# The last sequence mixes for k first, with r's parts and ReLU's result in buffers of their own, and every engine's order is written anew

## The chip, the cores and the metric

The kernel runs on the 8 cores of one Trainium2 chip; each core works on 4 of the 32 sequences and none talks to another. The metric is the device time of the slowest core in microseconds (us). The engines of a core are TensorE (PE in the profile), VectorE (DVE), ScalarE (ACT), GpSimd (POOL) and SyncE (SP), which here only issues DMAs. Each runs its own list of instructions in order and waits on semaphores.

## What is computed

Per sequence of 512 tokens with 256 channels, in float32:

```python
h = embedding(ids)                       # three tables, each with a projection to 256 channels
h = h + attention(layernorm(h))          # 16 heads of 16, rotary, causal
x = layernorm(h)
x_prev = shift(x, 1)                     # zero row first
xr = mu_r * x + (1 - mu_r) * x_prev
xk = mu_k * x + (1 - mu_k) * x_prev
r = sigmoid(xr @ W_r)
k = square(relu(xk @ W_k))
h = h + r * (k @ W_v)
```

## The kernel before

Every engine has a list in `ORDER`, written out as units `step.key`; a letter behind `@` in TensorE's list is the PSUM slot (A, B, C or L) that takes the result. For most steps the key is the sequence 0 to 3; for the attention steps it is the group 0 to 15, four groups of four heads to a sequence. A slot must be read out before TensorE writes it again.

The steps that the prediction speaks of:

- Start: `idx` turns the token ids into table rows (L869 to L874, VectorE); `gather` fetches embedding rows by an indirect DMA of GpSimd (L1020); `loadqkv` waits for the second gather of sequence 0 and then loads the attention weights. `qset` and `kset` clear the stacks `qs` (GpSimd, L1024) and `ks` (VectorE, L896). `neg` (L343) writes a constant row into `ks`. `sh`, `sl` on SyncE and `th`, `tl` on ScalarE copy the rotated queries and keys, split in a high and a low part, from `qk_hi`, `qk_lo` into the stacks (L315). For the first sequence all of these wait for `qset` and `kset`.
- Before attention: `E` transposes embeddings, `h` multiplies by the table projections, `s1`, `p1`, `n1` are the layer norm (statistics on VectorE, reciprocal root on GpSimd, result on either), `x` the transposes of it, `R`, `I`, `v` the projections, `add` the rotary sums (L781, L782), `hi`, `lo` the split, `hb` the sum of h and a bias (L1050, GpSimd).
- Attention: `M` score tiles for the row maxima (read by VectorE, L853 and L857), `T` the transpose of the maxima, `U` scores again for exp (ScalarE, L651), `D` the causal mask (GpSimd, L1012), `V` the product with v, `y` its read-out, `Y` and `Z` transposes that the last sequence uses.
- After attention, half by half (u is 0 or 1): `p` is the output projection, `s2`, `p2`, `n2` the second norm, `z` its transposes, `mix` the difference to the shifted tokens (L796), `mm` the four multiply-adds that make xr and xk, per 128 channels (L980). Each of r, k and a (a is the squared ReLU) is then split into a high part (`rh`, `kh`, `ah`, ScalarE, L725) and a low part (`rl`, `kl`, `al`, L828), because a product is made of three (high by high, low by high, high by low): 12 matmuls to a unit `r`, `k` or `o`. ScalarE reads out `r` with tanh (L747) and `k` with ReLU (L732); `sq` is the square (L804 on VectorE or GpSimd, L753 on ScalarE); `o` is read out times the gate (L988), and `f` adds the residual (L820).

Sequence 3 has buffers of its own (`own(b)` is 1): they lie in tensors of the attention that are free by then. In the kernel before, its r, k and a share one high buffer (`qk_hi[:, 0]`) and one low buffer (`qk_lo[:, 0]`), so `kh` waits until `r`'s matmuls have read them, and `ah` until `k`'s have. ReLU writes over xr:

```python
if name != "r" or n == 0:
    act.wait_ge(filled, place({"r": "p", "k": "r", "a": "k"}[name] + str(u), b))
whole = mix_k[n] if name == "k" else mix_r[n]
...
act.wait_ge(lo_done[n]["r"][u], turn(b) + 1)
```

The units of `ORDER` can be placed on any engine that can do them: `add`, `lo`, `mix`, `rl`, `kl`, `al`, `sq`, `f` on VectorE or GpSimd, `n` and `sq` on ScalarE or VectorE too. `fill` is a few matmuls of zeros whose result nobody reads.

## Time and profile before

| | before |
|---|---|
| median of 3 runs | 277.93 us (276.36 to 279.73) |
| the profiled execution, its own time | 275.67 us |
| its span, slowest core (7) | 273.9 us |
| PE busy | 249.6 us (91%), 2026 matmuls |
| DVE busy | 218.0 us (80%) |
| ACT busy | 167.5 us (61%) |
| POOL busy | 162.6 us (59%) |
| chain that ended last, by engine | PE 58%, DVE 13%, SP's queue 10%, DMA 8%, issue 4%, ACT 3%, POOL 2% |

The span runs from the first to the last instruction of the slowest core; the profiled execution's own time is 1.8 us longer. All rows are of core 7 unless they say otherwise. Busy shares are means over stages that have different limits, so the stretches of the rows below say more than the table. A timeline row has the start, the length, the engine and line, what is written from what, and in brackets the idle time before it and what ended that. Where instructions of one group overlap, the length is of all of them together.

### The profile page before, as it was taken

Reading aid. Unit: us, or ns where it says so; the run is one execution under the profiler, and the core shown is the slowest. Engines: PE = TensorE matmul, PEld = TensorE weight load, DVE = VectorE, ACT = ScalarE, POOL = GpSimd, SP = SyncE. Lnnn points to the kernel's source line nnn. Section 1 sums busy time; section 2 is a strip of 40 time slices with the busy share of each in tenths; the row PEclk is TensorE's granted clock in tenths of the full one; section 3 lists DMA queues with packets and bytes.
Section 4 is the critical chain, followed back from the end, with each engine's and each line's share of the span. In section 5 each row is a group of like instructions: output and inputs, shape, how many; then the busy total and the mean of one; then the engine's idle time right before and its main releaser. Section 6 shows DMA issues by size and latency. Waiting matters only on the chain.

```text
span 273.9 us, 5983 instructions; the slowest of 8 cores (269.0 to 273.9 us)
## 1 busy us (share of the span) xinstructions
PE 249.6 (91%) x2026; PEld 169.7 (62%) x2026; DVE 218.0 (80%) x550; ACT 167.5 (61%) x262; POOL 162.6 (59%) x208
## 2 busy tenths in 40 slices
PE   8658999969999899898999998999999999968895
PEld 3447787647545446466666765666457767438894
DVE  6733676999899988889798588888995897467976
ACT  1253445236896555584869757448897778764780
POOL 7635675567764164453799514887995495757300
PEclk9995999999999979999999999999999999999999
DMA  2685065062145135114410442443144212000013
GB/s 72 164 269 149 12 183 139 2 187 75 37 120 162 33 103 159 44 37 116 139 24 23 128 131 51 146 127 109 27 134 116 51 43 80 5 1 0 2 38 115
DMA packets 19667, 24.34 MB, mean 89 GB/s; under 512 B 6853, under 2 KB 11030, under 8 KB 19638
## 3 DMA queue, kind: packets, MB, share of 16 engines
q1 hardware_dynamic: 17910, 19.65, 25.2%
q0 software_dynamic: 768, 2.75, 3.6%
q10 hardware_dynamic: 960, 1.57, 2.0%
q8 instruction: 16, 0.26, 0.4%
q14 instruction: 13, 0.11, 0.1%
HBM read 7.18 MB, written 2.20 MB: 34 GB/s over the span
## 4 chain that ended last, share of the span: by engine, by line
PE 58%; DVE 13%; SPq 10%; DMA 8%; issue 4%; ACT 3%; POOL 2%; POOLq 0%; ACTq 0%
PE ps_pv L463 12%; PE ps_L L573 5%; SPq L315 5%; PE ps_L L518 4%; PE ps_C L432 3%; DMA bqk<-in_b_qk 3%; DMA qs<-maxT 3%; PE ps_C L449 3%; PE ps_B L449 2%; PE ps_A L449 2%; SPq L373 2%; DVE rowmax L853 2%; PE ps_C L496 2%; PE ps_A L496 2%; PE ps_A L432 2%
## 5 line engine op out<-in xcount | busy, mean ns | idle before, releaser
L1012 POOL TENSOR_SCALAR_AFFINE_SELECT probs<-probs 128x512 f32<-128x512 f32 x64 | 40.6, 645 | 50.4 <-ACT probs L651 50.2
L651 ACT ACTIVATE probs<-ps_A 128x1024 f32<-128x1024 f32 (+2 forms) x44 | 38.4, 873 | 12.7 <-PE ps_A L449 12.3
L463 PE MATMUL ps_pv<-probs,vx 128*17 128x128 f32 (+3 forms) x512 | 43.5, 442 | 0.0
L857 DVE CUSTOM_DVE_ANT_0 ps_C<-ps_C,cst 128x512 f32<-128x512 f32 (+1 forms) x54 | 33.5, 662 | 5.2 <-PE ps_C L432 5.2
L857 DVE CUSTOM_DVE_ANT_0 ps_B<-ps_B,cst 128x384 f32<-128x384 f32 (+1 forms) x44 | 26.0, 632 | 2.6 <-PE ps_B L432 2.1
L651 ACT ACTIVATE probs<-ps_B 128x1024 f32<-128x1024 f32 (+2 forms) x25 | 22.1, 884 | 8.7 <-PE ps_B L449 6.9
L651 ACT ACTIVATE probs<-ps_C 128x1024 f32<-128x1024 f32 (+2 forms) x27 | 24.2, 896 | 4.7 <-PE ps_C L449 3.6
L449 PE MATMUL ps_A<-qs,ks 64*128 64x128 f32 (+3 forms) x118 | 19.0, 360 | 1.7 <-ACT probs L651 0.9
L463 PEld LDWEIGHTS ps_pv<-probs,vx 128*17 128x17 f32 x512 | 10.7, 96 | 14.5 <-issue 9.5
L1020 POOL DMA_INDIRECT emb<-in_table,row_id x16 | 16.2, 1010 | 5.0 <-issue 2.6
L857 DVE CUSTOM_DVE_ANT_0 ps_A<-ps_A,cst 128x512 f32<-128x512 f32 (+1 forms) x30 | 18.5, 655 | 0.3 <-PE ps_A L432 0.3
L449 PEld LDWEIGHTS ps_A<-qs,ks 64*128 64x128 f32 x118 | 10.5, 184 | 12.1 <-ACT probs L651 4.1
L432 PE MATMUL ps_C<-ks,qs 62*128 62x512 f32 (+3 forms) x98 | 17.0, 379 | 0.9 <-issue 0.6
L857 DVE DVE_READ_ACCUMULATOR2_ANT rowmax<- 128x1 f32 x128 | 17.8, 139 | 0.0
L788 POOL TENSOR_TENSOR qk_lo<-rot,qk_hi 128x1024 fp32r<-128x1024 f32 x6 | 14.3, 2385 | 5.5 <-ACT qk_hi L700 5.5
L933 DVE SCALAR_TENSOR_TENSOR rot<-ps_L,bqk,rope 128x512 f32<-128x512 f32 x20 | 14.0, 742 | 2.6 <-PE ps_L L518 2.5
L432 PE MATMUL ps_B<-ks,qs 62*128 62x384 f32 (+3 forms) x88 | 14.1, 358 | 0.9 <-DVE maxT L865 0.9
L1050 POOL TENSOR_TENSOR hb<-h,bias_p 128x512 f32<-128x512 f32 x8 | 10.5, 1322 | 5.0 <-DVE bias_p L907 3.8
L449 PE MATMUL ps_C<-qs,ks 64*128 64x512 f32 (+3 forms) x66 | 11.8, 382 | 1.7 <-DVE rowmax L853 0.6
L838 DVE BATCH_NORM_STATS2 ln_stats<-h 128x6 f32<-128x256 f32 x28 | 10.4, 412 | 3.6 <-ACT h L678 3.5
L658 ACT ACTIVATE y_raw<-ps_pv 128x512 f32<-128x512 f32 x16 | 9.6, 597 | 5.7 <-PE ps_pv L463 3.3
L853 DVE TENSOR_REDUCE rowmax<-ps_C 128x4 f32<-128x1024 f32 (+1 forms) x11 | 11.3, 1025 | 1.8 <-PE ps_C L432 1.7
(374 smaller groups left out, 688.2 us busy)
## 6 DMA issues: line engine op xcount, KB each, us to landing
qs<-qk_hi SPq DMA_DIRECT2D x28, 128.0 KB, 2.5
ks<-qk_hi SPq DMA_DIRECT2D x28, 128.0 KB, 2.5
ks<-qk_lo SPq DMA_DIRECT2D x14, 128.0 KB, 2.4
qs<-qk_lo SPq DMA_DIRECT2D x14, 128.0 KB, 2.4
y<-y_raw SPq DMA_DIRECT2D x48, 32.0 KB
inv_rows<-inv_dram SPq DMA_DIRECT2D x12, 128.0 KB
out_h<-gate SPq DMA_DIRECT2D x6, 256.0 KB, 2.4
probs<-in_w_qkv SPq DMA_DIRECT2D x1, 768.0 KB, 6.2
```

Of the source, the lines that this page charges most:

```text
L315: engine.dma_start(stack[2 * k + j:P:8, HG * c:HG * c + HG, :].bitcast(F32), src[R64 * s:R64 * s + R64, c, j, :].bitcast(F32)).then_inc((h ...
L432: mm = pe.matmul(tiles[e][:, j, :], qs[R64 * e:R64 * e + KQK, hp, P * tb:P * tb + P], ks[R64 * e:R64 * e + KQK, hp, 0:width], start=not se ...
L449: mm = pe.matmul(bank(item, key, e)[:, width * j:width * j + width], ks[rows, hp, P * sbk:P * sbk + P], qs[rows, hp, P * sbk:T], start=(j ...
L463: mm = pe.matmul(ps_pv[32 * hd:32 * hd + D + 1, P * sbk:T], vx[par][:, sbk, HG * g + hd, :], probs[sbk][:, hd % 2, hd // 2, :], start=(sbk ...
L573: mm = pe.matmul(bank(item, key)[:, C * j:C * j + C], x[:, k, P * tb:P * tb + P], w[:, k, :], start=(m == 0), stop=(m == len(products) - 1))
L651: act.activation(to, src, ACT.Exp, scale=SCALE).then_inc(emptied[SLOT[item, key]], 1)
L788: engine.tensor_tensor(qk_lo[:, c], rot[0][:], qk_hi[:, c].bitcast(F32), ALU.subtract).then_inc(qk_lo_done, 1)
L853: dve.tensor_reduce(rowmax[:, g % 2, :, :, tb], src, AX.X, ALU.max).then_inc(emptied[SLOT[item, key]], 1)
L857: dve.tensor_tensor_reduce(out=src, in0=src, in1=mask[:, T - width:T], scale=1.0, scalar=LOWEST, op0=ALU.add, op1=ALU.max, accum_out=rowma ...
L933: dve.scalar_tensor_tensor(out=rot[m][:, j, :], in0=bank(item, key), scalar=bqk[:, 2 * c + j:2 * c + j + 1], in1=rope[:, m, :], op0=ALU.ad ...
L1012: pool.affine_select(out=diag, in_=diag, compare_op=ALU.is_ge, fill=0.0, base=0, pattern=[[0, HG], [1, P]], channel_multiplier=-1).then_in ...
L1020: pool.indirect_dma_start(out=emb[:, tb, 0:EW], out_offset=None, in_=table, in_offset=bass.IndirectOffsetOnAxis(ap=row_id[:, TB * b + tb:T ...
```

## The change

Two things change.

First, in the last sequence k goes first. `mm` makes the two halves of xk before those of xr; the high part of k takes the first buffer at once, without a wait for r; r's parts go to `qk_hi[:, 1]` and `qk_lo[:, 1]`; ReLU's result goes to `y`, which is free by then, so that it overwrites nothing of r. `ah` still waits for `k`'s matmuls. Sequences 0 to 2 keep their buffers and their waits.

Second, all five lists are new. The units are the same but for where some of them are placed. Two moves that no rows below show: in TensorE's list `E0.1` and `E2.1` now stand behind `v0.0`, where they stood ahead of it or of `x1.0`; and in ScalarE's list the six first copies into the stacks (`th0.0`, `tl0.0`) now stand together, behind `E1.2` and `E0.2`, and with `n10.1`, `E3.2`, `h0.2`, `v1.0`, `x0.1` and `x1.1` behind them. `add0.1`, `lo1.1` and `add1.2` go from VectorE to GpSimd, `n10.2` from VectorE to ScalarE; at the end `kl1.2`, `rl1.3`, `al1.3` and `f0.3` go from VectorE to GpSimd, `sq0.2` and `sq0.3` from VectorE to ScalarE, and `mix1.3` the other way, from GpSimd to VectorE. The diff, with excerpts of three lists (of SyncE's start, TensorE's end, GpSimd's start) and then all of the code:

```diff
@@ ORDER @@
-        "loadqkv.0 loadrest.0 neg.0 loadrope.0 sh0.0 sl0.0 mh.0 ml.0 sh1.0 sl1.0 mh.1 ml.1 yo.0 mh.2 ml.2 sl0.1 sh0.1 yo.1 "
+        "loadqkv.0 loadrest.0 loadrope.0 neg.0 sl0.0 sh0.0 mh.0 ml.0 sl1.0 sh1.0 mh.1 ml.1 yo.0 mh.2 ml.2 sh0.1 sl0.1 yo.1 "
...
-        "V0.15 Z0.3@C Y.14@B V1.15 V2.15 V3.15 Y.15@C fill0.16@1 fill5.16@1 z1.2@A Z1.3@B p0.3@L p1.3@B r0.2@L r1.2@C z0.3@B "
-        "z1.3@A k0.2@C k1.2@L fill4.16@1 r0.3@B r1.3@C o0.2@A k0.3@L k1.3@A o1.2@B o0.3@C o1.3@L fill2.16@2 fill1.16@3 "
...
+        "Y.14@A Z0.3@C V1.15 V2.15 V3.15 Y.15@A z1.2@B fill2.16@2 Z1.3@C p0.3@C p1.3@B r0.2@A r1.2@L z0.3@C k0.2@L z1.3@B "
+        "k1.2@A r0.3@C k0.3@L o0.2@A k1.3@B o1.2@L o0.3@B r1.3@L o1.3@A fill5.16@1 fill4.16@1 fill0.16@1 fill1.16@3 "
...
-        "qset.0 gather0.0 gather1.0 gather2.0 gather3.0 gather0.1 gather1.1 gather2.1 p10.0 p11.0 gather3.1 gather0.2 hb0.0 "
...
+        "gather0.0 gather1.0 gather2.0 gather3.0 gather0.1 gather1.1 p10.0 gather2.1 gather3.1 p11.0 gather0.2 gather1.2 hb0.0 "
+        "gather3.2 hb1.0 qset.0 hb0.1 hb1.1 gather2.2 p10.1 p11.1 p10.2 wrest.0 lo1.0 gather0.3 add0.1 gather1.3 lo0.1 D0.0 "
@@ -292,6 +291,16 @@
         def turn(b):
 
             return 0 if b == B - 1 else b
+
+        def mix_parts(name, n):
+
+            if name == "r" and n == 1:
+                return qk_hi[:, 1], qk_lo[:, 1]
+            return mix_hi[n], mix_lo[n]
+
+        def relu(n):
+
+            return mix_r[0] if n == 0 else y
 
         def bank(step, key, e=0):
 
@@ -550,8 +559,8 @@
             elif item[0] in "pro":
                 u = int(item[1])
                 n = own(b)
-                a_hi, a_lo, w_hi, w_lo = {"p": (y_hi[n], y_lo[n], wp_hi, wp_lo), "r": (mix_hi[n], mix_lo[n], wr_hi, wr_lo),
-                                          "o": (mix_hi[n], mix_lo[n], wv_hi, wv_lo)}[item[0]]
+                a_hi, a_lo, w_hi, w_lo = {"p": (y_hi[n], y_lo[n], wp_hi, wp_lo), "r": (*mix_parts("r", n), wr_hi, wr_lo),
+                                          "o": (*mix_parts("a", n), wv_hi, wv_lo)}[item[0]]
                 slot_free(pe, item, key)
                 if item[0] == "p":
                     if b == 0:
@@ -715,21 +724,22 @@
                 u, name, n = int(item[2]), item[0], own(b)
                 if name == "a":
                     act.wait_ge(*read_out(f"k{u}", b))
-                elif name == "r":
+                elif name == "rk"[n]:
                     act.wait_ge(mix_step[n], 3 * (2 * turn(b) + u) + 2)
                 else:
                     act.wait_ge(*read_out(f"z{u}", b))
-                if name != "r" or n == 0:
+                if name == "a" or n == 0:
                     act.wait_ge(filled, place({"r": "p", "k": "r", "a": "k"}[name] + str(u), b))
-                whole = mix_k[n] if name == "k" else mix_r[n]
-                act.activation(mix_hi[n][:, :, TH * u:TH * u + TH], whole[:, :, TH * u:TH * u + TH],
+                whole = {"r": mix_r[n], "k": mix_k[n], "a": relu(n)}[name]
+                act.activation(mix_parts(name, n)[0][:, :, TH * u:TH * u + TH], whole[:, :, TH * u:TH * u + TH],
                                ACT.Square if name == "a" else ACT.Copy).then_inc(hi_done[n][name], 1)
             elif item in ("k0", "k1"):
                 u = int(item[1])
                 act.wait_ge(filled, place(item, b))
                 n = own(b)
-                act.wait_ge(lo_done[n]["r"][u], turn(b) + 1)
-                act.activation(mix_r[n][:, :, TH * u:TH * u + TH], bank(item, key).rearrange("p (c t) -> p c t", c=KC),
+                if n == 0:
+                    act.wait_ge(lo_done[n]["r"][u], turn(b) + 1)
+                act.activation(relu(n)[:, :, TH * u:TH * u + TH], bank(item, key).rearrange("p (c t) -> p c t", c=KC),
                                ACT.Relu).then_inc(emptied[SLOT[item, key]], 1)
             elif item in ("z0", "z1"):
                 u = int(item[1])
@@ -750,7 +760,7 @@
                 u, n = int(item[2]), own(b)
                 act.wait_ge(*read_out(f"k{u}", b))
                 act.wait_ge(lo_done[n]["k"][u], turn(b) + 1)
-                act.activation(mix_k[n][:, :, TH * u:TH * u + TH], mix_r[n][:, :, TH * u:TH * u + TH], ACT.Square).then_inc(sq_done[n][u], 1)
+                act.activation(mix_k[n][:, :, TH * u:TH * u + TH], relu(n)[:, :, TH * u:TH * u + TH], ACT.Square).then_inc(sq_done[n][u], 1)
             elif item[0] == "n":
                 normalise(act, item, key)
             elif item == "wqkv":
@@ -800,7 +810,7 @@
                 engine.wait_ge(*read_out(f"k{u}", b))
                 n = own(b)
                 engine.wait_ge(lo_done[n]["k"][u], turn(b) + 1)
-                half = mix_r[n][:, :, TH * u:TH * u + TH]
+                half = relu(n)[:, :, TH * u:TH * u + TH]
                 engine.tensor_tensor(mix_k[n][:, :, TH * u:TH * u + TH], half, half, ALU.mult).then_inc(sq_done[n][u], 1)
             elif item in ("yn0", "yn1"):
                 c = int(item[2])
@@ -825,7 +835,8 @@
                 engine.wait_ge(hi_done[n][name], 2 * turn(b) + u + 1)
                 if name == "a":
                     engine.wait_ge(sq_done[n][u], turn(b) + 1)
-                engine.tensor_tensor(mix_lo[n][half], whole[half], mix_hi[n][half].bitcast(F32), ALU.subtract
+                hi, lo = mix_parts(name, n)
+                engine.tensor_tensor(lo[half], whole[half], hi[half].bitcast(F32), ALU.subtract
                                      ).then_inc(lo_done[n][name][u], 1)
 
         def layer_norm(dve, j, x, b, u):
@@ -976,10 +987,11 @@
 
                 half = slice(TH * u, TH * u + TH)
                 of = bank(f"z{u}", b).rearrange("p (c t) -> p c t", c=KC)
-                for j, c in ((0, 0), (0, 1), (1, 0), (1, 1)):
+                steps = ((0, 0), (0, 1), (1, 0), (1, 1))
+                for j, c in steps if n == 0 else steps[2:] + steps[:2]:
                     dve.scalar_tensor_tensor(out=(mix_r, mix_k)[j][n][:, c, half], in0=diff(n, u)[:, c, :],
                                              scalar=mu_less[:, j, c:c + 1], in1=of[:, c, :], op0=ALU.mult, op1=ALU.add
-                                             ).then_inc(emptied[SLOT[f"z{u}", b]] if (j, c) == (1, 1) else mix_step[n], 1)
+                                             ).then_inc(emptied[SLOT[f"z{u}", b]] if (j, c) == (1 - n, 1) else mix_step[n], 1)
             elif item in ("o0", "o1"):
                 u = int(item[1])
                 dve.wait_ge(filled, place(item, key))
```

GpSimd's list at the start, before: the clearing of `qs` is the first thing, then seven gathers, the first norm's three steps, and after another norm the sums `hb`.

```order
L1024 MEMSET qs 128x4096
L1020 DMA emb<-in_table,row_id 128x336 x7
L1030 ISA
L1030 TENSOR_SCALAR ln_var<-ln_mv 128x2
...
L1020 DMA emb<-in_table,row_id 128x336 x2
L1050 TENSOR_TENSOR hb<-h,bias_p 128x512 x2
L1020 DMA emb<-in_table,row_id 128x336 x3
L1050 TENSOR_TENSOR hb<-h,bias_p 128x512
```

The same place in the changed kernel: the list begins with six gathers, and the clearing of `qs` stands behind the first two `hb`.

```order
L1032 DMA emb<-in_table,row_id 128x336 x6
...
L1032 DMA emb<-in_table,row_id 128x336 x2
L1062 TENSOR_TENSOR hb<-h,bias_p 128x512
L1032 DMA emb<-in_table,row_id 128x336
L1062 TENSOR_TENSOR hb<-h,bias_p 128x512
L1036 MEMSET qs 128x4096
L1062 TENSOR_TENSOR hb<-h,bias_p 128x512 x2
L1032 DMA emb<-in_table,row_id 128x336
```

So the memset has moved from ahead of every gather to behind the first sequence's bias sums, where the rows are of the norm and of `hb`.

VectorE's list from behind the low part of the first q and k to the first score tile, before (L933 is the read-out of `R` and `I`, L920 the split of `x0` and `x1`, `ISA` on L857 a score tile):

```order
L838 BN_STATS ln_stats<-h 128x6 x2
L841 BN_AGGR ln_mv<-ln_stats 128x2 x2
L838 BN_STATS ln_stats<-h 128x6 x2
L841 BN_AGGR ln_mv<-ln_stats 128x2 x2
L630 TENSOR_SCALAR xn<-h,ln_rstd,ln_shift 128x256 x2
L933 SCALAR_TENSOR_TENSOR rot<-ps_B,bqk,rope 128x512 x2
L838 BN_STATS ln_stats<-h 128x6 x2
L841 BN_AGGR ln_mv<-ln_stats 128x2 x2
L933 SCALAR_TENSOR_TENSOR rot<-ps_C,bqk,rope 128x512 x2
L920 TENSOR_TENSOR x_lo<-ps_A,x_hi 128x2x256
L920 TENSOR_TENSOR x_lo<-ps_L,x_hi 128x2x256
L857 ISA ps_C,rowmax<-ps_C,cst 128x512
```

The same in the changed kernel (the lines are now L944, L931 and L868):

```order
L944 SCALAR_TENSOR_TENSOR rot<-ps_L,bqk,rope 128x512 x2
L849 BN_STATS ln_stats<-h 128x6 x2
L852 BN_AGGR ln_mv<-ln_stats 128x2 x2
L849 BN_STATS ln_stats<-h 128x6 x2
L852 BN_AGGR ln_mv<-ln_stats 128x2 x2
L944 SCALAR_TENSOR_TENSOR rot<-ps_B,bqk,rope 128x512 x2
L791 TENSOR_TENSOR rot<-rot 128x512
L792 TENSOR_TENSOR rot<-rot 128x512
L639 TENSOR_SCALAR xn<-h,ln_rstd,ln_shift 128x256 x2
L849 BN_STATS ln_stats<-h 128x6 x2
L852 BN_AGGR ln_mv<-ln_stats 128x2 x2
L931 TENSOR_TENSOR x_lo<-ps_C,x_hi 128x2x256
```

The last read-out of `I` stood just ahead of the splits L920; it and a rotary sum (L791, L792, before on GpSimd) now stand five rows up. One of the two norm results (L630, now L639) has changed places with ScalarE's.

ScalarE's list in the last sequence's mixing, before, from the second `z` (L741) on; `qk_hi<-rot` is the high part of r, k or a in sequence 3, `mix_hi` that of sequence 2:

```order
L741 ACTIVATE embT<-ps_A 128x2x256
L747 ACTIVATE gate<-ps_L 128x512
L725 ACTIVATE qk_hi<-rot 128x2x256 x2
L732 ACTIVATE mix_r<-ps_L 128x2x256
L732 ACTIVATE mix_r<-ps_C 128x2x256
L725 ACTIVATE mix_hi<-mix_r 128x2x256 x2
L747 ACTIVATE emb<-ps_B 128x512
L725 ACTIVATE qk_hi<-rot 128x2x256 x2
L753 ACTIVATE mix_k<-mix_r 128x2x256
L747 ACTIVATE emb<-ps_C 128x512
L732 ACTIVATE rot<-ps_L 128x2x256
L725 ACTIVATE qk_hi<-rot 128x2x256
```

And changed (L751 is `z`, L742 ReLU, L763 a square, L757 the gate):

```order
L751 ACTIVATE embT<-ps_B 128x2x256
L734 ACTIVATE qk_hi<-rot 128x2x256 x2
L742 ACTIVATE mix_r<-ps_L 128x2x256
L742 ACTIVATE mix_r<-ps_A 128x2x256
L734 ACTIVATE mix_hi<-mix_r 128x2x256
L763 ACTIVATE mix_k<-mix_r 128x2x256 x2
L734 ACTIVATE mix_hi<-mix_r 128x2x256
L734 ACTIVATE qk_hi<-rot 128x2x256 x2
L742 ACTIVATE y<-ps_L 128x2x256
L734 ACTIVATE qk_hi<-y 128x2x256
L763 ACTIVATE rot<-y 128x2x256
L757 ACTIVATE emb<-ps_C 128x512
```

The two squares of sequence 2 now stand together on ScalarE, the gate of sequence 3 (`emb<-ps_B` before) has gone to behind the square, and ReLU writes `y`.

## Rows read from the trace of the kernel before

**Rows 1.** Span and mean granted clock of two cores, the slowest last.

```profile
core 3: 269.7 us, clock 1.000
...
core 7: 273.9 us, clock 0.981
```

**Rows 2.** Stretches, core 7: length, then PE, PEld, DVE, ACT, POOL busy, clock, DMA.

```profile
46.00:60.00 14.00, 11.55 (x68) 7.24 (x65) 14.00 (x40) 3.83 (x7) 8.62 (x6) 1.00 0.23 66
60.00:240.00 180.00, 173.07 (x1560) 109.72 (x1558) 151.22 (x395) 127.70 (x193) 115.38 (x149) 0.99 0.30 87
240.00:254.00 14.00, 10.26 (x91) 8.21 (x90) 10.46 (x28) 7.79 (x15) 8.60 (x14) 1.00 0.00 1
254.00:270.00 16.00, 15.55 (x127) 14.93 (x128) 13.93 (x26) 10.26 (x19) 2.33 (x2) 1.00 0.07 25
```

**Rows 3.** VectorE's timeline at the start: start, us, line, operation.

```profile
2.45 1.88 DVE L869 TENSOR_SCALAR row_t<-ids_sb 128x16 int32<-128x16 int32 x1 [0.56 <-DMA ids_sb<-in_ids]
4.37 0.18 DVE L871 SCALAR_TENSOR_TENSOR row_far<-row_t,ids_sb 128x16 int32<-128x16 int32 x1
```

**Rows 4.** GpSimd's timeline at the start.

```profile
0.79 3.51 POOL L1024 MEMSET qs<- 128x4096 f32 x1 [0.29 <-POOLq L1102]
...
5.05 1.21 POOL L1020 DMA_INDIRECT emb<-in_table,row_id  x1 [0.75 <-DVE row_id L874]
```

**Rows 5.** Chain that ended last, at the start: start, us, what.

```profile
6.53 3.08 DMA emb<-in_table,row_id
...
10.06 7.20 DMA bqk<-in_b_qk
...
31.90 0.33 PE ps_B L484 x3
```

**Rows 6.** GpSimd's timeline: three sums of h with the bias.

```profile
29.52 2.56 POOL L1050 TENSOR_TENSOR hb<-h,bias_p 128x512 f32<-128x512 f32 x2 [3.84 <-DVE bias_p L907]
...
36.81 1.47 POOL L1050 TENSOR_TENSOR hb<-h,bias_p 128x512 f32<-128x512 f32 x1 [1.20 <-ACT h L678]
```

**Rows 7.** The sync engine's queue: issue of the first copies.

```profile
17.82 1.51 SPq L343 DMA_DIRECT2D ks<-h  x2
...
39.11 0.69 SPq L315 DMA_DIRECT2D qs<-qk_lo  x1
```

**Rows 8.** ScalarE's queue: its last issue of a first copy.

```profile
42.12 0.60 ACTq L315 DMA_DIRECT2D ks<-qk_hi  x1
```

**Rows 9.** The page's DMA issues: what, count, KB each, us from issue to landing.

```profile
ks<-qk_hi SPq DMA_DIRECT2D x28, 128.0 KB, 2.5
```

**Rows 10.** VectorE's timeline around the first score tiles.

```profile
45.40 1.41 DVE L933 SCALAR_TENSOR_TENSOR rot<-ps_C,bqk,rope 128x512 f32<-128x512 f32 x2 [0.68 <-PE ps_C L518]
...
47.92 0.69 DVE L857 CUSTOM_DVE_ANT_0 ps_C<-ps_C,cst 128x512 f32<-128x512 f32 x1
...
61.84 0.72 DVE L781 TENSOR_TENSOR rot<-rot 128x512 f32<-128x512 f32 x1
```

**Rows 11.** Chain that ended last, at the end.

```profile
254.09 0.64 PE ps_A L506 x4
...
262.51 1.41 PE ps_L L584 x12
...
268.23 1.67 PE ps_L L573 x12
...
269.93 0.70 DVE emb L988
```

**Rows 12.** TensorE's timeline: transposes and products of the last sequence's second half.

```profile
254.09 0.63 PE L506 MATMUL ps_A<-cst,emb 128*128 128x128 f32 x4 [0.99 <-DVE emb L630]
...
258.10 0.47 PE L573 MATMUL ps_B<-wr_hi,qk_hi 128*128 128x256 f32 x2 [0.30 <-POOL qk_lo L828]
```

**Rows 13.** ScalarE's timeline in the last sequence.

```profile
254.75 0.60 ACT L741 ACTIVATE embT<-ps_A 128x512 f32<-128x512 f32 x1 [0.50 <-PE ps_A L506]
```

**Rows 14.** GpSimd's timeline in the last sequence.

```profile
256.68 1.28 POOL L828 TENSOR_TENSOR qk_lo<-rot,qk_hi 128x512 fp32r<-128x512 f32 x1 [0.19 <-ACT qk_hi L725]
```

110 rows, old and new, of the table ORDER are left out of this document.

## The prediction

> **What bounds the kernel now.** I read the spans of the cores first: the slowest, core 7, took 273.9 us at a clock of 0.981, core 3 took 269.7 at 1.000 [rows 1]. So up to 4.2 us of the slowest core's time is luck with the granted clock, and a difference of under 1% (2.8 us) is about what a measurement of this kernel can't tell from no change. Then the busy times by stretch [rows 2]. From 60 to 240 TensorE is busy 173.07 of 180 us: it sets the pace, and 6.9 us of idle time is all that an order could win there. Two stretches are different. From 46 to 60 TensorE idles 2.45 us and VectorE not at all: there VectorE is the limit. From 240 to 254 TensorE idles 3.7 of 14: that is the last sequence's chain of read-out, norm and transposes, which each wait for the one before. From 254 on it is busy again (15.55 of 16). Before 46 the chain of waits leads through the ids, the first two gathers, the load of the attention weights (10.06, 7.20 long) and their split, and TensorE can do little ahead of that [rows 5]. So I look for gains at the start, on VectorE up to 60, and in the last 30 us.
>
> **The start: the memset that moves.** The profile shows a wait that no semaphore asks for. `row_t`, 16 elements a partition, takes 1.88 us on VectorE; `row_far`, of the same shape, 0.18 [rows 3]. `row_t` starts at 2.45 and ends at 4.33, and GpSimd's memset of `qs` runs from 0.79 to 4.30 [rows 4]. I read this as `row_t` held up by the memset until its end. The first gather (5.05) hangs on it, and all of the chain on the gather [rows 4, 5]. The new list has the memset far behind the gathers: `row_t` should take 0.18, so gathers, weights and the first projection come 1.88 - 0.18 = **1.7 us** earlier. If the reading is wrong (a slow first instruction of its kind), the gain here is nothing: 0 to 1.7, and I take 1.7, since the two ends lie 0.03 us apart.
>
> The Trainium skill says the same of such pairs (SBUF — State Buffer, "Who interferes with whom"): GpSimd and a VectorE instruction in a two-port mode, such as `tensor_scalar`, share a pair of ports, and the first to start keeps it for its whole length. By that rule the gain would be the 1.7 us in full, and the memset could hold up another such instruction at its new place.
>
> Against it stand E0.1 and E2.1, which TensorE did in waits ahead of `v0.0` and `x1.0` and now does behind the gate: 0.33 us each [rows 5]. TensorE reaches the first score tile 1.7 - 0.66 = 1.0 us earlier.
>
> What the memset meets at its new place: the sums `hb` start at 29.52 [rows 6], now 28.5. Two sums of 1.28, a gather of 1.2 between them and the memset of 3.51 end at 28.5 + 7.3 = 35.8, about where GpSimd stood idle for 1.20 us before its third sum at 36.81 [rows 6]. Behind it wait `neg` (1.51 of issue), which in the old order was out at 17.82, and SyncE's six copies, which took until 39.80 [rows 7]: 35.8 + 1.5 + 6 x 0.63 = 41.1 (0.60 to 0.69 each [rows 7, 8]), and 2.5 to land [rows 9], 43.6. ScalarE's six copies ended their issue at 42.72 [rows 8]; behind `E0.2` they will end at about 42.8 and land at 45.3. VectorE read the first score tile at 47.92 [rows 10], so both have some 2 us of cover, and the memset's move costs nothing while that lasts.
>
> **VectorE up to 63.** The read-out of `I1.0` (1.41 us at 45.40) stood between TensorE's last projection and the splits of `x0.1`, `x1.1`; it now comes four units earlier, when VectorE waits for TensorE anyway. The splits then hang on ScalarE: behind its copies (42.8) stand two activations of the norm (1.1), `E3.2`, `h0.2`, `v1.0`, `x0.1` and `x1.1`, each 0.5 apart and 0.60 long [rows 13]: 46.4. Two splits of 0.6, hidden but for the second and the first's end, bring the first tile at 47.2 instead of 47.92: 0.7 less. From there VectorE is never idle, and `add0.1`, two instructions from 61.84 that take 1.3 us, is gone to GpSimd [rows 10]. So by 63 the kernel is 0.7 + 1.3 = **2.0 us** ahead, the start's gain included. Bounds: 1.0 (VectorE's load given back by waits of TensorE's tiles) and 3.0 (ScalarE not in the way: 1.0 from TensorE and all of the 1.41, and a part of the 1.3).
>
> **60 to 240.** VectorE gives up `lo1.1`, `add1.2`, `n10.2`, some 3 us of work, in a stretch where TensorE is the limit; what is hidden wins little. All other swaps are of neighbours. I can't follow 1500 matmuls; a third of TensorE's 6.9 us of idle time either way, -2.3 to +2.3, bounds it, and I take **-0.3**, since less work on the second-busiest engine tends to help.
>
> **The last sequence.** Up to `p1.3` the lists ask for the same on the chain, so I keep the old times. TensorE did `z0.3` and then idled 0.99 us until the norm let `z1.3` go at 254.09 [rows 12]. Now `k0.2` (12 matmuls, 1.41 [rows 11]) stands in that gap. `z0.3` ended at 254.09 - 0.99 = 253.1 and the next unit's issue overlaps its end by some 0.15, so `k0.2` runs 252.95 to 254.4, `z1.3` 254.4 to 254.8, 0.3 late. Then `k1.2` wants `kl1.2`, which is now GpSimd's: 1.28 [rows 14] behind `kh1.2` (254.3) gives 255.7, TensorE idles 1.0. ScalarE has `z1.3` until 255.6, then `kh0.3`, `rh0.3` until 256.8; `rl0.3` on VectorE until 257.6 (0.7 long, as in [rows 11]); `r0.3` idles 0.45 for it. From there I walked each of the eight units left against its low part, its slot and ScalarE's queue (`kh1.3` is the tightest: four squares and a-parts ahead of it put it at 260.8, its low part at 261.6, and `k1.3` starts at 261.9), and found no wait above 0.1. Sum from 252.95: 10 units x 1.41, 0.44 for `z1.3`, 1.0 and 0.45 idle, 0.25 for the last one's drain (1.67 against 1.41) = 269.2, against 268.23 + 1.67 = 269.9 [rows 11]. That is **0.7 us** less; the end behind it (`o1.3`, `f1.3`, the store) is the same. Bounds: without any idle 267.7, 2.2 less; with three low parts dearer by 0.6 each (1.28 on GpSimd for 0.7) and two more squares of 0.6 on ScalarE all on the path, 3.0 more, 2.3 over the old time. Note how little r's freedom itself gives: r waited for GpSimd's subtraction of its own xr for 0.30 us [rows 12], not for k, and the gain is that k fills the wait for the norm.
>
> **Sum.** -2.0 - 0.3 - 0.7 = **-3.0 us**. The profiled execution's own time of 275.67 becomes 272.7. The median of the runs, 277.93, lies 2.3 above that execution; the same 3.0 off gives **274.9 us**.
>
> **Rivals.** (1) *The start's gain is kept and then given back*: 2.0 at 63, but new waits of TensorE between 60 and 240 cost 1.0, as TensorE's order is new in places where neither engine has slack, and the tail gives nothing, since `r1.3` still stands behind `o1.2` in slot L and ScalarE's list is in order, so that r hangs on k's steps by the queue if not by a buffer (the change then doesn't do what it says). -1.0: 276.9. For it: VectorE and TensorE are both full; against: most of the middle's list is as it was. (2) *All idle time closes*: 2.0, a fifth of the 6.9 (1.4), and 2.2 in the tail: -5.6, 272.3. (3) *Two engines at one port in the tail*: VectorE and GpSimd subtract side by side more often than before, and one of GpSimd's sums of 128x512 took 1.47 where two took 2.56 [rows 6]; if each of the three low parts on GpSimd waits for and holds up one of VectorE (0.6 once), the tail is 1.8 dearer: -1.2, 276.7. The Trainium skill has this as a rule (SBUF — State Buffer, "Who interferes with whom"): a VectorE instruction with two inputs in SBUF and a GpSimd one that reads SBUF exclude each other. (4) *Slower*: the memset holds the stacks. `neg`, 12 copies and the first tile all wait for it, and behind its end 1.5 + 3.8 + 2.5 = 7.8 us are needed. With tiles wanted at 47.0 it may end at 39.2; each us beyond costs one, and from 42.2 on (3.0 later) the kernel is slower. If GpSimd gets to it only after the third `hb`'s input, at 41.5, it ends at 45.0: 5.8 - 3.0 = +2.8, 280.7. For it: it now stands behind two sums that wait for the bias; against: the sum above has it end at 35.8.
>
> **Chances.** Forecast 0.48 (its own range 273.0 to 276.5, from the bounds of the start and the tail), rival 1 0.26, rival 3 0.08, rival 2 0.10, rival 4 0.08. The range 272.3 to 278.0 takes in rivals 1 to 3 and some of the clock's luck, and leaves out rival 4 and the tails of the others. Faster by over 1% means under 275.15: rival 2 and some three quarters of the forecast, 0.46; slower by over 1%, 0.08; the rest, 0.46.
>
> **What would show it.** `row_t` at 0.18 us and the first gather near 3.35: the start's step; `row_t` still long with no memset beside it: the step is wrong. The first score tile on VectorE near 47.2. The memset ending before 39. TensorE's last projection of the gate's product ending about 3 us earlier, and `k0.2` between the two `z` of sequence 3, with TensorE idle about 1.0 before `k1.2`. What would make it wrong above all is the middle, which I bounded and did not follow.

## The result and the profile after

| | before | changed |
|---|---|---|
| median (range) of 20 runs each | 277.84 us (275.48 to 280.93) | 279.70 us (277.90 to 282.55) |
| ratio, 95% interval | | 1.0096 [1.0072, 1.0120] |
| mean granted clock over runs and cores | 0.990 (99 runs, those beside the experiments) | 0.985 |
| profiled execution, own time | 275.67 us | 280.69 us |

The forecast was 274.9 us and a gain of 3.0; by the medians the change costs 1.9, by the ratio 1.0%. A few executions of every kernel ran in a slower state, most with one half of the chip behind the other; the medians include them, and the ratios, the mean clocks and the figures at full clock do not. The cores of the changed kernel:

```profile
core 3: 277.9 us, clock 0.982
...
core 5: 269.9 us, clock 0.993
...
core 7: 276.7 us, clock 0.967
```

The clock has to be counted separately. Over 99 runs of the kernel before (792 core spans) a line through span against mean granted clock has 270.4 us at full clock and 2.06 us more for each 0.01 less. With the same slope the changed kernel's mean span is 271.8 us at full clock. So 0.005 less clock is about 1.0 us of the loss, and 1.4 us are there at full clock too. Below, a kernel "at full clock" is its mean span brought there by this slope, or, in one trace, a time less 0.8 of what the granted clock took (time x (1 - clock), summed). "Half clock" is a granted clock of 0.5, 1.2 instead of 2.4 GHz.

**The start.** `row_t` and the first gather, against [rows 3, 4], then GpSimd's memset at its new place and VectorE's low part of the first q and k:

```profile
2.54 0.17 DVE L880 TENSOR_SCALAR row_t<-ids_sb 128x16 int32<-128x16 int32 x1 [0.43 <-DMA ids_sb<-in_ids]
2.75 0.18 DVE L882 SCALAR_TENSOR_TENSOR row_far<-row_t,ids_sb 128x16 int32<-128x16 int32 x1
```

```profile
3.44 1.21 POOL L1032 DMA_INDIRECT emb<-in_table,row_id  x1 [2.94 <-DVE row_id L885]
...
32.21 3.52 POOL L1036 MEMSET qs<- 128x4096 f32 x1
35.69 3.53 POOL L1062 TENSOR_TENSOR hb<-h,bias_p 128x512 f32<-128x512 f32 x2
```

```profile
35.36 2.70 DVE L798 TENSOR_TENSOR qk_lo<-rot,qk_hi 128x1024 fp32r<-128x1024 f32 x1 [0.77 <-ACT qk_hi L709]
38.29 1.41 DVE L944 SCALAR_TENSOR_TENSOR rot<-ps_L,bqk,rope 128x512 f32<-128x512 f32 x2 [0.23 <-PE ps_C L493]
```

`row_t` takes 0.17 us, the gather is 1.6 earlier, and the memset ends at 35.73: three steps as forecast. What the forecast did not have is that `hb0.1` and `hb1.1` start where the memset ends. Beside them `lo0.0` takes 2.70 us, where before it took 1.23, and they 3.53 where [rows 6] has 2.56. SyncE's first copy goes out 0.07 us behind `lo0.0`, since it is now one of a low part: the new list has `sl0.0` ahead of `sh0.0`. In the kernel before the first one was of a high part, which does not need `lo0.0`, and went out while VectorE was still at it:

```profile
35.94 0.63 SPq L315 DMA_DIRECT2D qs<-qk_hi  x1
```

In the changed kernel the last copy lands late (SyncE's queue, the chain of waits, then TensorE, then VectorE):

```profile
35.82 1.50 SPq L352 DMA_DIRECT2D ks<-h  x2
38.13 0.63 SPq L324 DMA_DIRECT2D ks<-qk_lo  x1
...
41.47 0.65 SPq L324 DMA_DIRECT2D ks<-qk_hi  x1
```

```profile
42.09 6.04 DMA qs<-qk_lo
...
48.27 0.50 PE ps_A L441 x2
```

```profile
48.27 0.50 PE L441 MATMUL ps_A<-ks,qs 62*128 62x512 f32 x2 [1.51 <-DMA qs<-qk_lo]
```

```profile
48.81 0.70 DVE L868 CUSTOM_DVE_ANT_0 ps_A<-ps_A,cst 128x512 f32<-128x512 f32 x1 [0.84 <-PE ps_A L441]
```

The copy issued at 42.09 takes 6.04 us, not the 2.5 of [rows 9]; TensorE waits 1.51 us for it, and the first score tile is read at 48.81 on this core. As a mean of the eight cores: `v0.0` at 21.0 us instead of 22.1, `R0.0` at 27.3 instead of 26.9, the first score tile at 48.0 instead of 46.0.

**60 to 240.** The row that answers [rows 2], in the same columns:

```profile
60.00:240.00 180.00, 169.94 (x1526) 107.79 (x1528) 147.77 (x396) 124.71 (x186) 118.84 (x144) 1.00 0.31 87
```

TensorE's idle time there is 10.1 us on this core, where it was 6.9 on core 7; as a mean of eight cores it is 8.9 instead of 7.3. A large piece that is new stands near 165. On VectorE (core 1), with its neighbours on SyncE's queue and on TensorE:

```profile
160.30 0.68 DVE L864 TENSOR_REDUCE rowmax<-ps_C 128x4 f32<-128x512 f32 x1
163.92 0.25 DVE L968 RECIPROCAL inv_sums<-sums 128x16 f32<-128x16 f32 x1 [2.93 <-DMA y<-y_raw]
164.09 0.21 DVE L876 TENSOR_TENSOR maxT<-ps_C,maxT 16x128 fp32r<-16x128 f32 x1
```

```profile
159.44 0.60 SPq L379 DMA_DIRECT2D sums<-y_raw  x1
160.09 2.42 SPq L382 DMA_DIRECT2D y<-y_raw  x4
162.61 0.51 SPq L387 DMA_DIRECT2D inv_dram<-inv_sums  x1
...
163.86 0.60 SPq L365 DMA_DIRECT2D qs<-maxT  x1
...
165.01 0.52 SPq L365 DMA_DIRECT2D qs<-maxT  x1
```

```profile
167.26 0.50 PE L458 MATMUL ps_C<-qs,ks 64*128 64x512 f32 x2 [0.84 <-DMA qs<-maxT]
```

The new list has `rc.7`, the reciprocals of group 7's sums, ahead of `T.9`, the transposed maxima of group 9. `rc.7` waits for the copies of `y_raw` that SyncE only issued from 159.44 on; VectorE stands still for 2.93 us with `T.9` behind it, the second copy of `maxT` goes out at 165.01, and TensorE waits 0.84 us for it (1.35 on core 5). In the kernel before the same two units of the same core:

```profile
159.69 0.28 DVE L865 TENSOR_TENSOR maxT<-ps_C,maxT 16x128 fp32r<-16x128 f32 x1 [0.34 <-ACT maxT L663]
...
164.01 0.25 DVE L957 RECIPROCAL inv_sums<-sums 128x16 f32<-128x16 f32 x1
```

**The last sequence**, on core 3, in answer to [rows 11, 12]: the first matmuls of `k0.2`, `k1.2` and `r0.3`, and the last ones of `o1.3`:

```profile
257.27 0.50 PE L593 MATMUL ps_L<-mix_hi,wk_hi 128*128 128x256 f32 x2
...
260.30 0.48 PE L593 MATMUL ps_A<-mix_hi,wk_hi 128*128 128x256 f32 x2 [0.91 <-POOL mix_lo L839]
...
262.25 0.47 PE L582 MATMUL ps_C<-wr_hi,qk_hi 128*128 128x256 f32 x2 [0.29 <-DVE qk_lo L839]
...
273.44 0.40 PE L582 MATMUL ps_A<-wv_hi,qk_lo 128*128 128x256 f32 x2
```

This is as forecast: `k0.2` runs while `z1.3` is awaited, `k1.2` waits 0.91 us for GpSimd's low part (forecast 1.0), `r0.3` 0.29 (0.45). From the read-out of group 15 to the end of the span it is 31.9 us instead of 32.3 on the two slowest cores. As a mean of eight cores it is 31.9 in e2, e5, e7, e8 and e14, which all have the changed end, where the seven cores of the kernel before that ran this stretch at full clock have 32.3: 0.4 to 0.5 won of 0.7 forecast. Two cores of the changed kernel, 6 and 7, have 33.4 instead, with a granted clock of 0.81 from 255 on.

### The profile page after: what moved, and what is told of

The parts are those of the page before. It is cut to its first block, busy times and chain, and to the rows that moved or that the text cites. A ratio compares the mean times of both kernels' runs of the same rounds, so it can differ in the third digit from the quotient of the medians.

```text
span 277.9 us, 5978 instructions; the slowest of 8 cores (269.9 to 277.9 us)
## 1 busy us (share of the span) xinstructions
PE 250.4 (90%) x2026; PEld 169.8 (61%) x2026; DVE 214.0 (77%) x544; ACT 168.3 (61%) x263; POOL 172.2 (62%) x213
## 4 chain that ended last, share of the span: by engine, by line
PE 43%; SPq 20%; DMA 11%; DVE 9%; issue 8%; ACT 5%; POOL 3%; ACTq 1%; DVEq 0%; POOLq 0%
SPq L324 13%; PE ps_pv L472 7%; DMA qs<-qk_lo 4%; PE ps_L L582 4%; PE ps_L L527 3%; DMA y<-y_raw 3%; SPq L382 3%; DMA bqk<-in_b_qk 3%; PE ps_L L505 3%; PE ps_C L458 2%; ACT probs L660 2%; PE ps_A L458 2%; PE ps_A L505 2%; PE ps_C L441 2%; PE ps_A L540 2%
## 5 line engine op out<-in xcount | busy, mean ns | idle before, releaser
L660 ACT ACTIVATE probs<-ps_A 128x1024 f32<-128x1024 f32 (+2 forms) x37 | 32.6, 882 | 12.3 <-PE ps_A L458 11.9
L868 DVE CUSTOM_DVE_ANT_0 ps_A<-ps_A,cst 128x384 f32<-128x384 f32 (+1 forms) x46 | 27.7, 644 | 5.6 <-PE ps_A L441 5.3
L660 ACT ACTIVATE probs<-ps_B 128x1024 f32<-128x1024 f32 (+2 forms) x30 | 25.7, 858 | 6.4 <-PE ps_B L458 6.0
L868 DVE CUSTOM_DVE_ANT_0 ps_B<-ps_B,cst 128x384 f32<-128x384 f32 (+1 forms) x44 | 26.4, 641 | 4.1 <-PE ps_B L441 4.0
L868 DVE CUSTOM_DVE_ANT_0 ps_C<-ps_C,cst 128x512 f32<-128x512 f32 (+1 forms) x38 | 23.6, 663 | 1.5 <-PE ps_C L441 1.5
L868 DVE DVE_READ_ACCUMULATOR2_ANT rowmax<- 128x1 f32 x128 | 17.8, 139 | 0.0
L441 PE MATMUL ps_A<-ks,qs 62*128 62x384 f32 (+3 forms) x90 | 15.0, 368 | 2.6 <-DMA qs<-qk_lo 1.5
L798 POOL TENSOR_TENSOR qk_lo<-rot,qk_hi 128x1024 fp32r<-128x1024 f32 x7 | 16.7, 2388 | 0.1
L458 PE MATMUL ps_A<-qs,ks 64*128 64x256 f32 (+3 forms) x102 | 16.1, 356 | 0.4 <-DVE rowmax L868 0.2
L944 DVE SCALAR_TENSOR_TENSOR rot<-ps_L,bqk,rope 128x512 f32<-128x512 f32 x20 | 14.0, 740 | 2.7 <-PE ps_L L527 2.5
L791 POOL TENSOR_TENSOR rot<-rot 128x512 f32<-128x512 f32 x6 | 7.7, 1282 | 10.2 <-DVE rot L944 10.2
L1042 POOL TENSOR_SCALAR ln_var<-ln_mv 128x2 f32<-128x2 f32 x16 | 3.7, 232 | 16.1 <-DVE ln_mv L852 15.3
L441 PE MATMUL ps_C<-ks,qs 62*128 62x256 f32 (+3 forms) x82 | 13.1, 358 | 0.3 <-DVE rowmax L864 0.2
L839 POOL TENSOR_TENSOR mix_lo<-mix_k,mix_hi 128x512 fp32r<-128x512 f32 x7 | 9.1, 1302 | 6.7 <-ACT mix_hi L734 6.7
```

Of the source, the lines that this page charges most:

```text
L441: mm = pe.matmul(tiles[e][:, j, :], qs[R64 * e:R64 * e + KQK, hp, P * tb:P * tb + P], ks[R64 * e:R64 * e + KQK, hp, 0:width], start=not se ...
L458: mm = pe.matmul(bank(item, key, e)[:, width * j:width * j + width], ks[rows, hp, P * sbk:P * sbk + P], qs[rows, hp, P * sbk:T], start=(j ...
L660: act.activation(to, src, ACT.Exp, scale=SCALE).then_inc(emptied[SLOT[item, key]], 1)
L798: engine.tensor_tensor(qk_lo[:, c], rot[0][:], qk_hi[:, c].bitcast(F32), ALU.subtract).then_inc(qk_lo_done, 1)
L868: dve.tensor_tensor_reduce(out=src, in0=src, in1=mask[:, T - width:T], scale=1.0, scalar=LOWEST, op0=ALU.add, op1=ALU.max, accum_out=rowma ...
L944: dve.scalar_tensor_tensor(out=rot[m][:, j, :], in0=bank(item, key), scalar=bqk[:, 2 * c + j:2 * c + j + 1], in1=rope[:, m, :], op0=ALU.ad ...
```

## The experiments

Lists are named as in `ORDER`. Times are medians; ratios are to the runs of the kernel before on the same chip, with 95% intervals. "Group 4 to 8" is the time at full clock from the read-out of group 4's product to that of group 8, mean of 8 cores: before 53.6, changed 55.0 (all other kernels with the changed middle 54.7 to 55.4, but for e10 and e15, where it is rearranged).

### The end alone, and the memset

```diff
@@ e1: the kernel before, with the changed code, and the changed lists from here on @@
+pe z1.2 | act z1.2 | dve mm0.2 | pool mix1.2
@@ e2: the changed kernel, pool @@
-gather0.0 ... hb1.0 qset.0 hb0.1
+qset.0 gather0.0 ... hb1.0 hb0.1
@@ e3: the kernel before, pool @@
-qset.0 gather0.0 ... hb1.0 gather1.2
+gather0.0 ... hb1.0 qset.0 gather1.2
@@ e4: the kernel before, pool @@
-qset.0 gather0.0 ... gather1.1 gather2.1
+gather0.0 ... gather1.1 qset.0 gather2.1
```

> The lists of before up to the last sequence's mixing, with the changed buffers and the changed lists from there on (the read-out of the last group and all ahead of it are as before). Theory: from the last group's read-out to the end the changed kernel takes 31.9 us where before took 32.3 to 32.4 on cores of a like clock; so this is 0.4 to 0.8 us faster than before, and all of the loss lies ahead of it. Rival (the tail is no better, the gain was hand work): within 0.2 us of before, or slower.

Measured: 277.47 us, 1.0024 [0.9992, 1.0056]. Group 15 to the end took 32.2 us. No gain that can be measured: the rival's case, by the time.

> The changed kernel with one unit moved: the memset of qs stands first in GpSimd's list again. Theory A (the memset at its late place holds neg and the copies into the stacks, and the first score tile waits for the last copy): the copies start about 2 us sooner, TensorE's wait for them (1.5 us) goes, the first score tile is at 47.5 or sooner, and the kernel is 1 to 2 us faster than the changed one, that is about equal to before. Theory B (the loss is made later, by the new order of the middle): within 0.5 us of the changed kernel, 1.5 to 2.5 us slower than before. By my prediction's start step it would be 1.7 us slower than the changed kernel.

Measured: 281.17 us, 1.0138 [1.0094, 1.0182]: slower than the changed kernel by 1.5 us, outside both theories and near the 1.7 of the forecast's start, but not by its way. `v0.0` is 0.9 us later again (21.9), yet the first score tile comes at 47.4 instead of 48.0, so the late memset costs the first tile 0.6 us on balance. What this kernel loses against the changed one it loses behind the first tile: 0.9 us more by the read-out of group 0, and at full clock 1.2 more between those of groups 4 and 12. No run shows why.

> The kernel before with one unit moved: the memset of qs stands behind the first two sums with the bias, as in the change; nothing else. In SyncE's list neg still stands ahead of the rope load, so the rope load now waits for the memset too, and with it the first rotation. Theory A: slower than before by 3 us or more, since the first rotation needs the rope table (before it was there 9 us ahead). It shows the price of the queue behind neg; row_t is at 0.18 us. Rival (the start has slack for it): within 1 us of before.

Measured: 291.78 us, 1.0510 [1.0458, 1.0562]. In this SyncE list `neg` stands ahead of the load of the rotary table, so the table waits for the memset: 14 us. The changed list puts the load first, and so is spared this.

> The kernel before with one unit moved: the memset of qs stands behind the sixth gather, where GpSimd waits anyway, so that neither the ids nor the copies wait for it. row_t takes 0.18 us and the first gather starts near 3.4. If an earlier gather brings the start forward as the prediction had it: 1.0 to 1.7 us faster than before. If the loads take it back, as the changed kernel's trace looks (second gather landed 0.5 us earlier where it was issued 1.6 earlier, the weights 0.3 earlier): 0 to 0.5 us faster.

Measured: 278.14 us, 1.0019 [0.9988, 1.0050]. The first gather is at 3.4 to 3.6, but the weights are split at 14.2 to 17.5, hardly earlier than in the kernel before (15.2 to 17.6), `v0.0` is at 21.9 instead of 22.1, and `R0.0`, behind more half clock, at 27.5 instead of 26.9. **The early gather alone wins no time here**, and the forecast's start was built on it.

### Which part of the lists

```diff
@@ e5: before's lists up to here, then the changed ones @@
+pe M0.0 | act U0.0 | dve M0.0 | pool D0.0 | sp mh.1
@@ e6: the changed lists up to here, then before's, with its code @@
+pe M0.0 | act U0.0 | dve M0.0 | pool add0.1 | sp mh.1
@@ e7: the changed kernel, pe (act, dve, sp likewise before's from U1.1, T.1, ml.2) @@
-V1.0 ... M5.3 R0.2 M0.4 T.3 U5.2 V1.2
+V1.0 ... U4.2 R0.2 U5.2 M0.4 T.3 V1.2
@@ e8: the changed kernel, pe and act @@
-E1.1 v0.0 E0.1 x1.0 bias.0 E2.1 R0.0 E3.1 I0.0 | h0.1 hi0.0
+E1.1 E0.1 v0.0 E2.1 x1.0 bias.0 R0.0 I0.0 E3.1 | hi0.0 h0.1
@@ e13: the kernel before, pe @@
-E1.1 E0.1 v0.0 E2.1 x1.0 bias.0 R0.0
+E1.1 v0.0 E0.1 x1.0 bias.0 E2.1 R0.0
@@ e14: as e5, act @@
-th1.0 n10.2 tl1.0 U0.0 U1.0 v0.1 hi0.1 v1.1
+th1.0 tl1.0 U0.0 U1.0 v0.1 hi0.1 v1.1 n10.2
```

> The first four score units and all that follows as in the changed kernel, every list up to the first score tile as in the kernel before (the memset of qs first, E0.1 and E2.1 ahead of v0.0 and x1.0, the first copies in the old places). Theory S+M (the loss has two places: about 2.3 us up to the read-out of the first group, about 2.0 between the read-outs of the first and the fourth group, and 0.4 won in the last sequence): the read-out of the first group at 70.1 on average over the cores as before, 33.9 from there to that of the fourth as in the changed kernel, median 277.9 + 2.0 - 0.4 = 279.4. Rival S (all of the loss is the start's, the rest only hands it on): 277.5.

Measured: 281.90 us, 1.0127 [1.0080, 1.0173]. The seam spoiled it: `n10.2` on ScalarE stood ahead of the first exp and waited for GpSimd, so the first exp came 6.6 us behind ScalarE's copy of the first maxima instead of 4.1. e14 repeats it without that.

> The complement: every list up to the first score tile as in the changed kernel, from there on as before, with the code before. Theory S+M: read-out of the first group at 72.4 as in the changed kernel, 31.5 from there to that of the fourth as before, no gain in the last sequence: median 277.9 + 2.3 = 280.2, as slow as the changed kernel or slower. Rival M (the start's 2.3 us would be made up for by idle time later, and the middle's lists are what costs): 278 to 278.5.

Measured: 279.24 us, 1.0037 [1.0009, 1.0065]. At full clock 271.3, 0.9 over the kernel before; mean clock 0.985. The median lies between the 280.2 of theory S+M and the 278 to 278.5 of rival M.

> The changed kernel with the orders of before on TensorE, ScalarE, VectorE and SyncE in one place only, between the units U1.1 and U0.3 (about 66 to 95 us: U5.2 ahead of M0.4, M0.4 one unit further behind the last reader of the first stacks). Theory S+M: TensorE's wait for the copy qs<-qk_lo near 91 (0.8 to 1.4 us in the changed kernel) goes, 31.5 to 32.5 instead of 33.9 between the read-outs of the first and the fourth group, median 279.7 - 1.5 to 2.0 = 277.7 to 278.2. Rival (the wait there only shows how late the start was, or the 3 us at half clock near 98 come whatever the order): the 33.9 stay and the median is 279.2 to 279.9.

Measured: 281.01 us, 1.0114 [1.0071, 1.0157]. The 33.9 us stay, so the wait is not the orders' there, as the rival has it, but the time is above its range too, and no run shows why. A wait at `M0.4` was in the kernel before as well (0.9 us on average, 1.4 in the changed one).

> The changed kernel with four swaps taken back at its start: E0.1 ahead of v0.0, E2.1 ahead of x1.0, E3.1 behind I0.0, and hi0.0 ahead of h0.1 on ScalarE; the memset stays where the change puts it. Theory G (the start is late since TensorE does E0.1, E2.1 and E3.1 behind the gate of v0.0, at half clock, 1.5 us from v0.0 to R0.0 and 0.3 each at I0.0 and hi0.0): from v0.0 to R0.0 4.8 instead of 6.3 on average, first copy near 35.5 instead of 38, first score tile near 46 instead of 48, median 279.7 - 1.5 to 2.0 = 277.7 to 278.2. Rival P (the start is late since the memset and two sums on GpSimd hold up the low part lo0.0 and neg): the copies start when neg is out, the first tile moves by under 0.7, median 279.0 to 279.7.

Measured: 282.52 us, 1.0148 [1.0110, 1.0187]. Neither: the first tiles came at 49 to 51, since the memset started at 33.7 instead of 31.8 on average, and `neg` with it, and all 8 cores ran some 7 us at half clock near 18 to 27. The kernel shows one thing besides. Here `lo0.0` runs beside the memset and is done before the sums start, and it is not lengthened (core 3, VectorE, then GpSimd):

```profile
35.76 1.22 DVE L800 TENSOR_TENSOR qk_lo<-rot,qk_hi 128x1024 fp32r<-128x1024 f32 x1 [0.52 <-ACT qk_hi L711]
```

```profile
33.43 3.50 POOL L1038 MEMSET qs<- 128x4096 f32 x1
36.90 2.55 POOL L1064 TENSOR_TENSOR hb<-h,bias_p 128x512 f32<-128x512 f32 x2
```

> The kernel before with one piece of the changed start: E0.1 behind v0.0 and E2.1 behind bias.0 on TensorE (and their read-outs on ScalarE in that order), the memset first as before. The prediction priced this at 0.66 us. Theory G (the move itself is dearer: x1.0 and R0.0 come 1.3 us later relative to v0.0, and the 3 to 7 us at half clock near 20 become more common, since TensorE has less to do ahead of the gate): first score tile 0.7 to 1.5 later, mean granted clock 0.986 or less, median 277.9 + 1.0 = 278.9. Rival W (it costs 0.33 to 0.66 at the start and the wait for the second sequence's copies takes it up; the clock does not depend on it): mean clock 0.989 to 0.992 as before, median 277.5 to 278.2.

Measured: 277.49 us, 0.9991 [0.9953, 1.0028], mean clock 0.990. Rival W holds: at full clock the move adds 0.2 us between `v0.0` and `R0.0`, and nothing to the end.

> As e5_old_start_new_rest, but with n10.2 on ScalarE behind v1.1, so that no norm of the next sequence stands ahead of the first exp (there it held the first exp 2.5 us). Theory Q+T (the rest of the changed lists costs 1.5 us at full clock between the read-outs of groups 4 and 8, by rc.7, and 0.2 after that, and wins 0.6 behind the last read-out; the start costs the changed kernel 0.4 and a granted clock lower by 0.004, 0.9 us): read-out of the first group at 70.1, 55.0 to 55.4 from group 4 to group 8, median 277.9 + 1.1 = 279.0. Rival (the start's lists cost nothing and the clock goes with the rest's waits): 279.7, mean clock 0.985.

Measured: 277.27 us, 0.9982 [0.9948, 1.0017]; mean clock 0.992; at full clock 271.2, 0.8 over the kernel before; group 4 to 8 took 55.0. So with the old start the rest of the change neither wins nor loses a time that can be measured, and **the changed kernel is 1.1% slower than itself with the old start**. The 279.0 expected was too high: at full clock the loss is 0.8 us instead of 1.1, and the clock was higher than the kernel before's.

### The wait at rc.7

```diff
@@ e9: the changed kernel, dve @@
-M5.9 rc.7 T.9 M0.10 M1.10 M2.10
+M5.9 T.9 M0.10 M1.10 rc.7 M2.10
@@ e10: as e9, and sp @@
-ro.4 yo.7 ro.6 rb.4 mh.9 ro.5 ml.9
+ro.4 yo.7 mh.9 ml.9 ro.6 rb.4 ro.5
@@ e11: the kernel before, dve @@
-al0.0 T.9 add0.3 M0.10 M1.10 rc.7
+al0.0 rc.7 T.9 add0.3 M0.10 M1.10
```

> The changed kernel with one unit moved on VectorE: rc.7 (the reciprocals of group 7's sums) behind M1.10, where the kernel before has it, instead of ahead of T.9. Theory Q (in the changed kernel VectorE idles 2.9 us at rc.7 for the landing of y_raw's copies, with the transposed maxima of group 9 behind it, and TensorE then idles 0.8 to 1.4 us for the copies of maxT): T.9 on VectorE near 161.7 instead of 164.1 on core 1, the second copy of maxT one place earlier in SyncE's queue; from the read-out of group 4 to that of group 8 54.0 to 54.5 us at full clock instead of 55.0 to 55.4 (53.6 in the kernel before), median 279.7 - 0.6 to 1.2 = 278.5 to 279.1. Rival D (SyncE's queue holds the copies of maxT behind ro.6 and rb.4 anyway, or TensorE's new order there is what costs): the 55.0 to 55.4 stay, median 279.4 to 280.

Measured: 281.80 us, 1.0196 [1.0148, 1.0245]; group 4 to 8 took 54.8, TensorE's wait for the copies of `maxT` in 143 to 171 was 1.94 us on average, where the changed kernel has 1.22. Rival D, as far as the wait goes: SyncE's queue holds the copies anyway. The median is 1.8 above its range; at full clock the kernel is at 272.2 (changed 271.8), and its mean clock is 0.980.

> As the one with rc.7 moved, and on SyncE the two copies of maxT for group 9 (mh.9, ml.9) ahead of ro.6, rb.4 and ro.5. Theory Q: the rest of the wait goes, 53.6 to 54.0 us at full clock from group 4's read-out to group 8's, TensorE idle under 0.3 on a copy of maxT there; median 279.7 - 1.4 = 278.3. Rival D: no difference to the changed kernel, 279.4 to 280. Rival Q2 (SyncE's queue alone is the cause): the whole gain comes here and none with rc.7 alone.

Measured: 279.87 us, 1.0115 [1.0078, 1.0152]. Group 4 to 8 took 53.3 us, 1.7 less, and the wait is gone; so far theory Q. But of the next copies of `maxT`, in 168 to 190, TensorE now waits 1.78 us (before 0.37, changed 0.72). At full clock the kernel is at 271.0 (changed 271.8, before 270.4); the median shows none of it, since its mean clock is 0.982.

> The kernel before with that one unit moved the other way: rc.7 ahead of T.9 on VectorE. Theory Q: VectorE waits some 2.5 to 3 us at rc.7, T.9 comes 3 us later than 159.7 on core 1, TensorE idles 0.8 to 1.2 us for the copies of maxT, 54.6 to 54.9 us at full clock from group 4's read-out to group 8's instead of 53.6, median 277.9 + 1.0 = 278.9. Rival D: no change, 277.5 to 278.3.

Measured: 279.41 us, 1.0096 [1.0059, 1.0132]. **`rc.7` moved ahead of `T.9` costs the kernel before 1.0%, 1.7 us at full clock**; group 4 to 8 took 55.5. This is theory Q, though `T.9` comes 0.9 us later on core 1 and not 3. VectorE and TensorE there, core 1:

```profile
160.45 0.25 DVE L958 RECIPROCAL inv_sums<-sums 128x16 f32<-128x16 f32 x1 [2.27 <-DMA y<-y_raw]
160.62 0.22 DVE L866 TENSOR_TENSOR maxT<-ps_C,maxT 16x128 fp32r<-16x128 f32 x1
```

```profile
160.89 0.49 PE L433 MATMUL ps_C<-ks,qs 62*128 62x512 f32 x2 [1.08 <-DVE maxT L866]
...
164.35 0.50 PE L450 MATMUL ps_A<-qs,ks 64*128 64x512 f32 x2 [0.94 <-ACT probs L652]
```

### GpSimd's sums beside VectorE

```diff
@@ e17: the changed kernel, pool @@
-qset.0 hb0.1 hb1.1 gather2.2 p10.1 p11.1 p10.2
+qset.0 gather2.2 p10.1 p11.1 hb0.1 hb1.1 p10.2
```

> The changed kernel with GpSimd's sums hb0.1 and hb1.1 behind p11.1 instead of right behind the memset. Theory H (the low part lo0.0 takes 2.70 us on VectorE instead of 1.23 because the two sums, which start where the memset ends, run beside it, and SyncE's first copy goes out 0.07 us behind its end): lo0.0 back at 1.2 to 1.5 us, the first copy at R0.0 + 9.5 or less instead of + 10.2 (neg's issue, which ends 1.5 us behind the memset, is next), first score tile some 0.8 us earlier relative to R0.0, median 279.7 - 0.3 to 0.8 = 278.9 to 279.4. Rival (lo0.0 is slow for another reason, or the copies are ScalarE's to send): lo0.0 stays at 2.7, nothing moves, 279.7.

Measured: 282.29 us, 1.0210 [1.0169, 1.0251]. `lo0.0` is back at 1.23 us and the first copy at `R0.0` + 9.7 instead of + 10.4: theory H's mechanism is shown, for 0.7 us of the start. But the kernel is 1.1% slower than the changed one, not faster. The sums at their new place hold up the norm instead, whose two instructions took 0.74 us in the changed kernel:

```profile
34.15 1.23 DVE L800 TENSOR_TENSOR qk_lo<-rot,qk_hi 128x1024 fp32r<-128x1024 f32 x1 [0.77 <-ACT qk_hi L711]
...
42.91 2.67 DVE L641 TENSOR_SCALAR xn<-h,ln_rstd,ln_shift 128x256 f32<-128x256 f32 x2 [0.32 <-POOL ln_shift L1049]
```

```profile
42.84 2.59 POOL L1064 TENSOR_TENSOR hb<-h,bias_p 128x512 f32<-128x512 f32 x2
```

### Tries at a faster kernel

```diff
@@ e12: as e1, e16: the kernel before, pe @@
-R0.2 U5.2 M0.4 T.3 V1.2 V2.2 M1.4
+R0.2 U5.2 T.3 V1.2 V2.2 M0.4 M1.4
@@ e15: as e14, with e10's moves, pe @@
-R0.2 M0.4 T.3 U5.2 V1.2 V2.2 M2.4
+R0.2 T.3 U5.2 V1.2 V2.2 M0.4 M2.4
@@ e18: as e14, with e15's pe, and sp @@
-sl0.1 yo.1 ro.0 mh.3 ml.3 rb.0
+sl0.1 mh.3 ml.3 yo.1 ro.0 rb.0
```

> A try at a faster kernel: before's lists up to the last mixing and the changed code and lists from there (as in e1_tail_only, 277.5), and on TensorE the first score tile of the second sequence, M0.4, behind T.3, V1.2 and V2.2 instead of ahead of them. TensorE idles 1.07 us for the landing of the second sequence's stack copies ahead of M0.4 (84.94 on core 1), in both kernels. If the wait is M0.4's alone, T.3, V1.2 and V2.2 fill it: 1.0 us, and another 0.5 where the 3 us at half clock near 94 to 100 no longer follow it: 276.0 to 276.5. If VectorE's maxima are late by as much instead, nothing: 277.5.

Measured: 276.60 us, 0.9969 [0.9925, 1.0013]. The median is near the gain expected; the interval takes in no gain as well.

> The kernel before with M0.4 behind T.3, V1.2 and V2.2 and nothing of the change: what that move gives by itself, and by the difference to e12_before_tail_and_m04_later (276.6) what the changed end of the lists gives on top. If the move is all: 276.6 to 276.9, the end worth under 0.3. If the changed end is worth the 0.3 to 0.6 that its traces show behind the last read-out: 277.0 to 277.2.

Measured: 276.46 us, 0.9960 [0.9919, 1.0000]. **This is the fastest kernel here**, by 1.1 us if the middle of the interval is taken; its upper end is no gain. TensorE's idle time in 78 to 95 falls from 1.81 to 1.12 us, and at full clock the kernel is at 269.4, 1.0 below the kernel before. With the changed end on top (e12) there is nothing more.

> As e14_old_start_new_rest_no_stall, with the three waits that the traces named taken out: rc.7 behind M1.10, mh.9 and ml.9 ahead of ro.6, M0.4 behind T.3, U5.2, V1.2 and V2.2. If each gives what it gave by itself (1.7 at full clock up to group 8, of which the next copies of maxT took 1.4 back in e10; 0.9 for M0.4), median 277.0 to 277.8; if the copies of maxT for group 10 no longer take it back, 276. Rival (each wait taken out comes back at the next queue of SyncE): 278.5 to 279.

Measured: 278.57 us, 1.0001 [0.9970, 1.0031]. Waits of 1.16 and 1.62 us for later copies of `maxT` took the place of those removed, and all 8 cores fell to half clock near 92 to 100. At full clock it is at 269.3, 1.1 below the kernel before and 1.9 below e14; its mean clock, 0.980, takes all of that back.

> A try at a faster kernel: e14_old_start_new_rest_no_stall (277.3) with M0.4 behind T.3, U5.2, V1.2 and V2.2, and on SyncE the copies of maxT for group 3 ahead of yo.1 and ro.0, since in e15 TensorE's wait went from M0.4 to those copies (1.16 us). If M0.4's 0.94 us of idle time go and nothing takes their place: 276.3, as e16_before_m04_later. If they come back at another copy: 277.3 or more.

Measured: 279.66 us, 1.0091 [1.0052, 1.0130]. `M0.4` now makes VectorE's maxima late: TensorE waits 2.55 us for a `rowmax`, and from about 95 on it has half clock for 6 us and more, in all 8 cores. Core 1, TensorE's row and two stretches (us, PE busy, granted clock, DMA):

```profile
92.88 0.51 PE L459 MATMUL ps_A<-qs,ks 64*128 64x512 f32 x2 [2.55 <-DVE rowmax L869]
```

```profile
94.00:102.00 8.00, 7.72 (x45) 0.57 0.40 113
102.00:110.00 8.00, 8.00 (x74) 1.00 0.50 144
```

## Why the prediction was wrong

**The step that failed is the 2.0 us by 63: a first score tile 0.7 earlier and `add0.1` away from VectorE, 1.3.** The tile came 2.0 us later, 48.0 instead of 46.0 as a mean of the cores (48.81 on core 3, where the forecast compared with core 7's 47.92, the latest of the kernel before's eight). Of the 1.3 for `add0.1` nothing is to be seen by the read-out of group 0: from the first tile to it are 24.3 us at full clock, where the kernel before takes 24.1. Means of eight cores, and in the last column the time at half clock up to 30 us:

| us | `v0.0` | `R0.0` | first tile | group 0 read out | half clock |
|---|---|---|---|---|---|
| before | 22.1 | 26.9 | 46.0 | 70.1 | 3.4 |
| changed | 21.0 | 27.3 | 48.0 | 72.4 | 6.4 |
| e4: before, memset in a gap | 21.9 | 27.5 | 46.5 | 70.6 | 5.1 |
| e6: changed start, old rest | 20.8 | 26.5 | 47.1 | 71.4 | 4.3 |
| e2: changed, memset first | 21.9 | 27.2 | 47.4 | 72.7 | 3.8 |
| e14: old start, changed rest | 21.4 | 26.0 | 45.0 | 69.4 | 2.1 |

*From the gather to `v0.0`.* The reading of `row_t` was right, and the gather is 1.6 us earlier. The forecast carried 1.7 undiminished to the first projection. Between them stands the load of the weights, 7.20 us in [rows 5], in a stretch where the DMA engines are 0.90 busy (core 3's 10 to 18, below); it is not a fixed delay that moves with its issue. Over the nine traced kernels with the memset behind the gathers the weights are split at 15.8 and `v0.0` comes at 21.0, over the eleven with the memset first at 16.7 and 22.0. So 1.0 us of the 1.6 gets as far as `v0.0`; e4 alone has only 0.2 of it.

*From `v0.0` to `R0.0`.* Here the gain is lost. On most cores without half clock in it this stretch takes 4.1 us, and 4.3 with `E0.1` and `E2.1` behind the gate (so those cost 0.2, not 0.66, as e13 shows too); with 5 to 6 us of half clock in it, it takes 6.3 to 7.0. In the changed kernel all eight cores had half clock there, 4.8 us on average, and in the kernel before three, 1.6 on average: some 1.3 us, which the forecast had in no term.

*From `R0.0` to the first tile.* It takes 20.7 us instead of 19.1, and in e2, with the memset first, 20.2. So the larger part of the 1.6 belongs to the new lists around the copies, where SyncE begins with the low parts; this is read from traces, as no run puts the copies alone back. Two sizes were wrong. The last copy landed 6.04 us after its issue (5.5 to 5.9 on the four cores where the trace has its landing) and not 2.5, which is the median of all copies: the low parts of this first sequence, the ones whose landing was recorded, took 2.9 to 4.4 in the kernel before already. And `lo0.0` took 2.70 for 1.23, stretched by the sums behind the memset (e17). Rival 4 had the place (the memset holds the stacks) but not the way: the memset ended where forecast, and what queued behind it did the harm. Rival 3's mechanism is real (e17), but it acted in the start, where nobody had priced it.

The Trainium skill (SBUF — State Buffer, "Who interferes with whom") says that a VectorE instruction with two inputs in SBUF and a GpSimd one that reads SBUF exclude each other, and that a `tensor_scalar` in a two-port mode is held in the same way. This trace agrees for both: `lo0.0` 2.70 against 1.23 us, and in e17 the norm's two `tensor_scalar` 2.67 against 0.74. The memset alone, which only writes, did not lengthen `lo0.0` (1.22 in e8). But the first to start did not keep the ports here: on core 3 `lo0.0` was 0.33 us ahead of `hb0.1`, and yet `hb0.1` took its full speed of 1.28 us, and only `hb1.1` was lengthened, to 2.16; it was so on all eight cores.

**60 to 240, -0.3:** wrong in sign. In the traces at full clock the changed kernel takes 1.7 us more from the read-out of group 0 to that of group 15: it wins 0.7 up to group 4, and loses 1.3 up to group 8 and 1.0 more up to group 12. The place of the 1.3 is that of `rc.7` ahead of `T.9`, which by itself costs the kernel before 1.9 between these read-outs (e11). The forecast dismissed the middle with "all other swaps are of neighbours"; this one is of neighbours. What it missed is that the two do not wait for the same thing: `rc.7` waits for DMAs issued two units earlier on SyncE, `T.9` for TensorE, and SyncE's list was changed at the same place. The 1.0 between groups 8 and 12 is open: every kernel with the changed middle takes 50.0 to 50.9 us there, every other 48.9 to 49.4, and no run takes it apart. The middle as a whole stayed inside the forecast's bound of +2.3.

**The last sequence, -0.7:** right in mechanism, 0.4 to 0.5 in the traces; with the changed end alone (e1) 0.2 of it. In the medians e1 and e12 do not show it.

**The clock** was in no term. The changed kernel has 0.985 on average, the kernel before 0.990, 1.0 us. In the traces, core by core, 45 of the 72 cores of kernels that have the memset behind the gathers ran 5 us or more at half clock before 30 us, and 24 of 88 of those that have it first. Core 3 of the changed kernel (stretch, PE busy, granted clock, DMA share, GB/s):

```profile
10.00:18.00 8.00, 6.02 (x29) 1.00 0.90 232
18.00:26.00 8.00, 5.58 (x27) 0.57 0.47 152
26.00:34.00 8.00, 8.00 (x39) 1.00 0.23 65
```

That the moved memset alone does this is supported by e4 (0.986, nothing else moved) but not settled: e2, with the memset first and the rest of the changed start, has 0.985 too, and 7 of its 8 cores fell to half clock near 88 to 102. What makes the clock fall there, no run shows. At full clock the two halves of the change nearly add up: 0.9 for the start (e6) and 0.8 for the rest (e14), against 1.4 for the whole. In the medians they do not: 1.0 and -0.8 us, against 1.9. The mean clocks, 0.985, 0.992 and 0.985, account for most of the difference.

## What to carry to other kernels

A time won ahead of a load is won only as far as the load moves with it, and only until the next wait or the clock takes it back: test it by moving the one instruction before building a sum on it. When lists are written anew, look for each unit that waits for a DMA and ask what stands behind it in its queue; two neighbours that wait for different things are not a free swap. In e10, e15 and e18 a wait removed from a kernel whose TensorE is 96% busy came back at the next queue, so follow it there before pricing it. To compare kernels that differ by 1%, bring their spans to one clock with one slope: e15 is 1.1 us better than the kernel before in this way, and no better in its median.

## What the hardware showed

- A stack copy landed 2.5 us after its issue as the median of the kernel before [rows 9]. The first sequence's low parts took 2.9 to 4.4 there, and the last copy of the changed kernel 6.04, when SyncE's six and ScalarE's six went out in the same 4 us (before, SyncE's were out 2.9 us ahead of ScalarE's last [rows 7, 8]).
- One `tensor_tensor` of VectorE with two inputs in SBUF took 1.23 us alone, 1.22 beside GpSimd's memset (e8) and 2.70 beside GpSimd's sums (e17 against changed); two `tensor_scalar` took 0.74 and, beside the sums, 2.67. GpSimd's two sums beside them took 3.53 and 2.59, 2.56 by themselves.
- TensorE idle for 2.55 us at 90.3, then at half clock from about 95 for 7 us (e18, core 1; all 8 cores have 6 us or more). Over all traces but e3's, 42 of the 61 cores whose longest idle time of TensorE between 82 and 95 us was 1.15 to 2.4 us had half clock between 88 and 106, and 38 of the 84 with a shorter one. So a longer idle time goes with half clock more often, but half clock came without it too: in four cores of e16, the fastest kernel, where the longest was 0.6.
- The stretch from `v0.0` to `R0.0` takes 4.1 us at full clock; each us at half clock made it some 0.4 us longer (4.1 us with none, 6.6 with 5.9, cores 1 and 7 of the kernel before).
- Over the whole kernel a change of 0.01 in the mean granted clock goes with 2.1 us of 278, less than the 2.8 that proportion would give.
